# Issuing the attention scores one unit ahead, behind the first half of the weights product

## The edit

The scores of unit u + 1 are issued in unit u, right behind `weights(u, 0)`. The transpose of their maxima, and ScalarE's copy of it, move from the middle of unit u to behind `attended(u - 1)`. VectorE's row maxima move from the end of unit u (for u + 2) to behind the first piece of the spectrum of unit u (for u + 1). The scores of unit 1 leave the prologue.

```diff
 def fwd(hf, nxt=0):
...
                     if nxt and g == 4:
                         job("mt", 0, act_mt, 1, 1)
-                        scores(1, 1)
...
                 for u in range(UNITS):
                     job("st", 2 * u, act_exp, 2 * u + 1)
+                    if u + 1 < UNITS:
+                        scores(u + 1)
                     if u not in (0, MIDDLE + 1):
                         weigh(u - 1, 1)
                     if layer0:
                         input0(INPUT_AT[u])
                     if u + 2 < UNITS:
                         job("qkv", u + 2, dve_v, u + 3)
-                    if u + 2 < UNITS:
-                        job("mt", u + 1, act_mt, u + 2)
                     job("st", 2 * u + 1, act_exp, 2 * u + 2)
-                    if u + 2 == UNITS:
-                        job("mt", u + 1, act_mt, u + 2)
                     if layer0:
                         input0(INPUT_LATE_AT[u])
                         conv(CONV_AT[u])
                     if u not in (0, MIDDLE + 1):
                         job("ot", u - 1, act_cat, u)
+                    if u + 1 < UNITS:
+                        job("mt", u + 1, act_mt, u + 2)
                     weigh(u, 0)
-                    if u + 2 < UNITS:
-                        scores(u + 2)
...
# TensorE: the same moves, with weights(), scores(u + 1, i, 0), maxima(u + 1, i, 0)
...
# ScalarE
                         if u + 2 < UNITS:
-                            maxima(u + 1, i, 0)
                             keys(u + 2, i, 0)
                         exponentials(u, 1)
                         if u + 2 < UNITS:
                             queries(u + 2, i)
-                        if u + 2 == UNITS:
-                            maxima(u + 1, i, 0)
                         if layer0:
                             input0(INPUT_LATE_AT[u])
                         if u not in (0, MIDDLE + 1):
                             attended(u - 1)
+                        if u + 1 < UNITS:
+                            maxima(u + 1, i, 0)
...
# VectorE
                             spectrum(u // 8, u % 8, 0)
+                        if u + 1 < UNITS:
+                            row_max(u + 1, i, 0)
                         if u not in (0, MIDDLE + 1):
                             normalise(u - 1, 1)
...
                         normalise(u, 0)
-                        if u + 2 < UNITS:
-                            row_max(u + 2, i, 0)
...
                         value_rest(u, n, 1)
-                        row_max(u, n, 1)
+                        if u == 0:
+                            row_max(u, n, 1)
```

More of the change, by code:

```diff
@@ L610, in forward @@
                             maxima(0, img, 1)
-                            scores(1, img, 1)
                 def inverse(j):
@@ L736, in program @@
                         weights(u, 0)
+                        if u + 1 < UNITS:
+                            scores(u + 1, i, 0)
                         if u not in (0, MIDDLE + 1):
@@ L752, in program @@
                             attended(u - 1)
+                        if u + 1 < UNITS:
+                            maxima(u + 1, i, 0)
                         weigh(u, 0)
-                        if u + 2 < UNITS:
-                            scores(u + 2, i, 0)
                         if layer0 and u in STAT_AT:
```

## The computation

```python
def _local_mixer(x1, w_qkv, b_qkv, pos_emb):      # 8x8 windows, 4 heads of 8 channels
    ...
    qkv = jnp.einsum('bnc,dc->bnd', xw, w_qkv) + b_qkv
    q, k, v = jnp.split(qkv, 3, axis=-1)
    ...
    q = q * hc ** (-0.5)
    sim = jnp.einsum('bhic,bhjc->bhij', q, k) + pos_emb
    attn = jax.nn.softmax(sim, axis=-1)
    out = jnp.einsum('bhij,bhjc->bhic', attn, v)
    ...
# _global_mixer: rfft2, amplitude and phase scaled per channel, irfft2, abs
x = x + _L0_conv_ref(_gn(x), L0_conv_W, L0_conv_b)
x = x + _L1_conv_ref(_gn(x), ...)
```

## Baseline

| what | value |
|---|---|
| time, median of 3 runs | 11709.56 us (11697.0 to 11710.79) |
| the profiled execution | 11702.29 us, span 11700.5 us |
| TensorE matmul (PE) busy | 9951.4 us, 85% |
| VectorE (DVE) busy | 7831.4 us, 67% |
| ScalarE (ACT) busy | 6977.5 us, 60% |
| GpSimd (POOL) busy | 3146.6 us, 27% |
| scores, L672, PE | 738.7 us busy; 963.0 us idle before them |
| f32 part of weights, L725, PE | 2887.8 us busy; 105.9 us idle before it |
| weigh, L696, PE | 981.1 us busy; 31.7 us idle before it |

### One profiled run, no edit

The page is one execution under the profiler, slowest core; times in us unless marked ns, Lnnn a source line. Parts: engine busy times, 40 slices in busy tenths (PEclk is TensorE's granted clock), DMA queues, the critical chain, the costliest instruction groups (busy, mean ns, idle before and its releaser), DMA issues.

```text
span 11700.5 us, 233139 instructions
## 1 busy us (share of the span) xinstructions
PE 9951.4 (85%) x92418; PEld 7890.9 (67%) x92418; DVE 7831.4 (67%) x11209; ACT 6977.5 (60%) x9665; POOL 3146.6 (27%) x1551
## 2 busy tenths in 40 slices
PE   5888888888888888888888888888888888888887
PEld 4666666666666666666666666666666666666666
DVE  5676676676666766667667676676676766766665
ACT  4556665566655666556666556665566655666555
POOL 1223222232222322223223222232232222322223
PEclk9999999999999999999999999999999999999998
DMA  2101111111111111110111101111011111111100
GB/s 43 35 21 23 36 36 35 22 22 36 37 35 28 15 36 36 36 34 14 31 36 36 36 20 24 36 36 36 21 23 36 37 35 25 18 36 36 36 21 21
DMA packets 1695782, 354.78 MB, mean 30 GB/s; under 512 B 1626000, under 2 KB 1629072, under 8 KB 1694608
## 3 DMA queue, kind: packets, MB, share of 16 engines
q1 hardware_dynamic: 1620880, 204.15, 11.4%
q10 hardware_dynamic: 73728, 134.25, 3.0%
HBM read 136.87 MB, written 134.22 MB: 23 GB/s over the span
## 4 chain that ended last, share of the span: by engine, by line
issue 38%; PE 27%; POOL 13%; DVE 12%; ACT 9%; ACTq 1%; SPq 0%; POOLq 0%; DMA 0%; DVEq 0%
POOL pr L1436 7%; PE large L725 6%; PE large L799 4%; DVE qm L1280 2%; PE large L716 2%; PE large L672 2%; PE large L656 2%; PE large L652 1%; DVE g L1323 1%; PE large L729 1%; ACT ks L937 1%; ACT qm L949 1%; PE large L581 1%; PE large L591 1%; PE small L696 1%
## 5 line engine op out<-in xcount | busy, mean ns | idle before, releaser
L1436 POOL TENSOR_TENSOR pr<-pr 128x1024 bf16<-128x1024 f32 x1024 | 2017.0, 1970 | 6381.3 <-ACT pr L1002 6361.2
L725 PE MATMUL large<-qm,ks 128*128 128x256 f32 x8192 | 2887.8, 454 | 105.9 <-issue 98.9
L1002 ACT ACTIVATE pr<-large 128x1024 f32<-128x1024 f32 x1024 | 1048.6, 1024 | 1224.2 <-PE large L729 1211.7
L1263 DVE TENSOR_REDUCE mx<-large 128x16 f32<-128x1024 f32 x1024 | 1206.5, 1220 | 597.2 <-PE large L672 584.6
L672 PE MATMUL large<-ks,qm 128*128 128x128 bf16 x8192 | 738.7, 259 | 963.0 <-ACT qm L949 567.1
L725 PEld LDWEIGHTS large<-qm,ks 128*128 128x128 f32 x8192 | 1437.4, 220 | 124.2 <-issue 123.8
L1280 DVE TENSOR_SCALAR qm<-qs,head 64x512 f32<-64x512 f32 x1024 | 928.5, 945 | 763.7 <-PE large L729 475.2
L729 PEld LDWEIGHTS large<-mt,pick 128*128 128x128 bf16 x8192 | 870.0, 106 | 733.6 <-issue 175.5
L672 PEld LDWEIGHTS large<-ks,qm 128*128 128x128 bf16 x8192 | 639.6, 116 | 996.2 <-issue 994.7
L729 PE MATMUL large<-mt,pick 128*128 128x128 bf16 x8192 | 1211.3, 233 | 0.0
L570 PE MATMUL large<-qp,conv_w 128*128 128x512 bf16 x4608 | 1042.5, 380 | 14.7 <-DVE qp L1184 14.7
(11 more groups left out here) (138 smaller groups left out, 19075.3 us busy)
## 6 DMA issues: line engine op xcount, KB each, us to landing
gfo<-x SPq DMA_DIRECT2D x512, 256.0 KB, 4.0
out<-planes ACTq DMA_DIRECT2D x512, 256.0 KB, 2.2
vt<-vs SPq DMA_DIRECT2D x2048, 32.0 KB, 2.9
qm<-pos_t SPq DMA_DIRECT2D x16, 64.0 KB
ks<-c_eye SPq DMA_DIRECT2D x16, 32.0 KB
xt<-L_conv_W SPq DMA_DIRECT2D x2, 144.0 KB
dft_h<-c_dft_h SPq DMA_DIRECT2D x1, 128.0 KB
inv_h<-c_inv_h SPq DMA_DIRECT2D x1, 128.0 KB
```

Of the source, the lines that this page charges most:

```text
L725: nc.tensor.matmul(o, ks[:, u % 2, 4 * s + a, :], qm[:, u % 2, 4 * s + a, :], start=True, stop=False)
L1002: act(pr[:, s, :, :], slots.get("st", 2 * u + s)[:, :].rearrange("p (a n) -> p a n", a=4), ACT.Exp)\
L1263: v.tensor_reduce(mx[:, u % 2, s * 16:(s + 1) * 16], slots.get("sm", 2 * u + s, nxt)[:, :].rearrange("p (n j) -> p n j", j=TOK), AX.X, ALU ...
L1436: eng.tensor_tensor(w.bitcast(bf16)[:, 0::2], w, w.bitcast(bf16)[:, 1::2], ALU.subtract)\
```

## Expected

The prediction took TensorE's waits in the 512 attention units, moved from the scores to `weigh`, to set the time. Terms of +478, +34, -102 and +97 gave +507 us, taken down a little for slack: 12,180 us, range 11,900 to 12,450.

## Timing with the edit

New time over old: 1.0736, so slower.

The change made the kernel slower: 12559.76 us (median of 4 runs, 12548.86 to 12565.66) against 11703.28 us (11691.72 to 11710.79) before. The ratio is 1.0736, with a 95% interval of 1.0723 to 1.0749. That is 856 us more. The forecast had been 12,180 us with a range of 11,900 to 12,450: the direction was right, and the loss was nearly double the 477 us that were forecast.

What follows compares the result with a forecast made beforehand.

Steps and rivals of the forecast that it cites:

- The scores' wait should nearly vanish: TensorE's wait before the scores in the attention stage, 963 us in all, nearly goes once they follow the next weights product.
- `weigh` must wait until ScalarE has emptied the attended block: In the small PSUM ring, `weigh(u, 0)` waits for ScalarE's copy of unit u - 1; the pair ends near 2 us later.
- The sum: Changes over the attention units: +478 us, +34 us, -102 us, and +97 us for about 97 that hardly waited; +507 us.
- the term that had hidden waits for VectorE as won: In 127 units whose scores' wait ended with VectorE's `vs`, the new order wins 0.8 us on average, -102 us.
- Some low clock: Part of the pair's 2 us delay, beside 0.6 us of copy and 1 us of `weigh`; no size of its own.
- The strongest other side: ScalarE's copy ends earlier in most units, hidden VectorE waits (396 us) are won, about 11,500 us; faster had 0.08.

## Looking back

### Why the prediction was right in direction and wrong in size

**The main cause.** The kernel was 856 us (7.4%) slower because the change altered whose emptying TensorE waits for, in both rings of PSUM buffers. In the small ring the first half of `weigh` came to take the buffer of the attended block, which ScalarE copies into `cat` late in its unit. In the large ring the second half of `weights` came to take that of scores just issued, whose row maxima VectorE had not yet taken, and `project` that of the first half of `weights`. With the transpose of the maxima put back, which restores the small ring, and VectorE's row maxima ahead of its filter pieces, the kernel took 11953.74 us: 606 of the 856 us were gone, with the scores still in their new place. The other 250 us stay open.

**"The scores' wait should nearly vanish": right.** 963 us of idle time before the scores became 0.

**"`weigh` must wait until ScalarE has emptied the attended block": right.** TensorE waited 1220.4 us there, 416 times, up to 4.4 us. The unit that the prediction read closely, with a forecast of about 2 us more, grew by 2.2 us (from 14.2 to 16.4). The sum had +478 us for the 239 units whose scores had waited for ScalarE's queries and +34 us for the 49 that had waited for VectorE's. All but 5 of these lie in units 0 to 8 of an image (counted from 0), which together became 18.4 us longer per image, 570 us in the 31 images of the loop. That is near the 512 us, with some luck: single units grew by 0.6 to 3.8 us where the sum had 2.0 for each. The small ring alone accounts for less. With only the move of the maxima in the kernel before, and the scores in their old place, the kernel took 12070.39 us, 371 us more; put back in the kernel with the row maxima first, the same step was worth 391 us.

**The failed step: the term that had hidden waits for VectorE as won.** The sum took 102 us off for the 127 units whose scores had waited for VectorE's `vs`, 0.8 us each, as if nothing else held TensorE there. All 127 lie in units 9 to 13 of an image. These five became 7.5 us longer per image, 232 us in 31 images. The difference of 334 us is nearly all of the 349 us between the 507 us of the sum and the measured 856. Unit 9 alone grew by 7.0 us: TensorE waited about 5.2 us before the second half of its `weights` for row maxima, which stood on VectorE behind two filter pieces, one of which waited for GpSimd. With the row maxima ahead of the filter pieces and nothing else, unit 9 was only 0.1 us longer than before on average and the kernel took 12344.67 us, 215 us less and inside the forecast's range. Even then the five units together were 1.0 us longer than before, not 3 us shorter as in the sum, so nothing was won.

**Why it failed: the large ring was never written down.** The prediction checked the order of the small ring (pv, ot, mt, pv) and treated the large buffers as unchanged. Before, their order was scores, scores, `weights` 0, `project`, `weights` 1; three buffers back from `project` and from `weights` 1 lay scores issued ahead of `weights` 0, which VectorE reduced while TensorE was busy with `weights` 0 (in one unit the scores ran at 3880.38 us, the row maxima from 3882.02 to 3884.38, `project` at 3885.82). Afterwards it is `weights` 0, scores, scores, `project`, `weights` 1: three back from `project` lie the exponentials' input of the same unit, and three back from `weights` 1 the scores of the same unit. TensorE then waited 289.8 us before `weights` 1 for row maxima, where it had waited for none, and 108.6 us before `project` for exponentials instead of 15.5.

**What is left.** With the small ring put back and the row maxima first, 250 us remain (11953.74 against 11703.35 us). By the profiled executions TensorE is idle for 165 us more there than in the kernel before, and its matmuls take 85 us longer. It waits 457 us before `project` and 171 us before the input transposes for ScalarE's exponentials, both through the large ring, and 164 us before the group statistics for ScalarE's copy into `cat`, through the small one; the last has the same buffer before it as ever, but the scores no longer run in between. Moving ScalarE's filter pieces and sizes behind the exponentials took the first wait down to 80 us, but the time only by 47 us, and the same move made the kernel before 446 us slower. How the 250 us divide among these is not shown.

**"Some low clock": right, and larger than it sounded.** The matmuls are the same, and they took 170.5 us more, at a mean granted clock of 0.909 instead of 0.927. In the unit shown of the changed kernel, after a wait of 4.17 us, the clock granted to TensorE was 0.50, its lower level of 1.2 GHz. The stretches below give length, busy us of PE, PEld, DVE, ACT, POOL (and instructions), then the granted clock, DMA share and GB/s:

```profile
4156.90:4161.10 4.20, 0.12 (x2) 0.00 (x0) 3.85 (x10) 4.13 (x7) 1.90 (x1) 0.94 0.00 0
4161.10:4164.00 2.90, 2.82 (x38) 2.37 (x39) 1.05 (x5) 2.82 (x5) 0.00 (x0) 0.50 0.02 6
4164.00:4167.00 3.00, 3.00 (x14) 1.99 (x13) 0.33 (x1) 3.00 (x4) 0.00 (x0) 0.50 0.00 0
4167.00:4170.00 3.00, 1.98 (x49) 1.88 (x46) 2.90 (x5) 2.97 (x3) 0.00 (x0) 0.93 0.01 3
```

Before the change a wait of 2.83 us was followed by a stretch at 0.50 from 3880.38 to 3883.00 us, and the next 3 us had 0.97. What runs right behind the wait has changed, too. Before, the first work behind it was the bf16 scores, 1.1 us at full clock and 1.9 us here. Now it is `weigh` and then the whole f32 product of `weights`, whose pairs took 1.17 us instead of 0.65. The Trainium skill, in "TensorE: Matmul & The Clock Gate", section "Part 1: The HAM clock gate", says that the granted clock has two levels, half and full, and that idling brings the lower one; these rows agree.

**The strongest other side** was that the copy would come early enough, so that the hidden waits for VectorE were won: about 11,500 us. That didn't happen. In the second half of an image the units hardly changed (-0.2 to +0.9 us in units 10 to 13). The copy was early there, and `weigh` waited for it 0.9 to 1.1 us; the waits for row maxima before `weights` and for the exponentials before `project` took the rest of what was won. Only the last unit was 2.2 us shorter, behind one that was 3.3 us longer.

**Why a single repair misled.** With only the maxima put back, the wait of 1220 us before `weigh` was gone and the kernel took 12606.19 us, no faster. TensorE reached the next dependence in its program earlier and waited there, 446 us for the row maxima before `weights` and 535 us for the exponentials before `project`. Here cutting one chain showed nothing until the next was cut too: with the row maxima first as well, the same repair was worth 391 us.

### What to carry to other kernels

Where PSUM outputs take turns in a ring by order of issue, moving one output changes the predecessor of every output after it. Write the order of each ring for a whole unit, before and after, and for each output name who empties the buffer that it takes and how lately that was asked for; here the output three places back had been work of an earlier unit and became work of the same one. The Trainium skill, in "Perfetto Trace Analysis", section "Optimization Strategy", says that the same gap repeating on the engine that should be busy can mean too few SBUF or PSUM buffers for the next tile; the wait before `weigh`, 416 times in 512 units, was such a gap, and here the number of buffers was the same before and after, only their order of use changed.

When a wait is removed and the time stays, repair the next owner of the wait in the same kernel before acquitting the first: putting the small ring back was worth nothing alone and 391 us with the row maxima first.

When a sum credits a wait as won, ask in those very units what else TensorE may come to wait for: here a forecast of -102 us for them came out at +232.

### What was not expected

A move on ScalarE that delays only filter pieces of 1.0 to 1.2 us with their table loads of 1.3 us, and the sizes for layer 0, cost 446 us in the kernel before (12149.65 against 11703.35 us), through VectorE, whose program has those pieces ahead of `normalise`. A probe that reorders an engine with slack needs its control in the old kernel; without it the 47 us of the same move in the repaired kernel would have been read as the price of the exponentials.
